# Adding the high and the low halves of the features in the same PSUM columns

## What was changed

The low half of each feature is added into the same 256 PSUM columns as the high half. For each mask block there are two matmuls of 256 columns instead of one of 512, one per half, with the same mask block as weights. `post` then reads `ps_a` once instead of twice, and its steps are counted to 6 instead of 7.

```diff
                 for kk in range(f * HK, (f + 1) * HK):
                     for b in range(2):
-                        last = nc.tensor.matmul(ps_a[e][:, :], m[:, kk, b, :], g[:, 2 * kk + b, :],
-                                                start=(kk == 0 and b == 0), stop=(kk == NK - 1 and b == 1))
+                        for part in range(2):
+                            last = nc.tensor.matmul(ps_a[e][:, 0:D], m[:, kk, b, :],
+                                                    g[:, 2 * kk + b, part * D:(part + 1) * D],
+                                                    start=(kk == 0 and b + part == 0),
+                                                    stop=(kk == NK - 1 and b + part == 2))
...
-                STEPS = 7
+                STEPS = 6
...
                 link(nc.vector.scalar_tensor_tensor(x1[:, e, :], ps_a[e][:, 0:D], deg[:, 2:3], own[:, e, :],
                                                     ALU.mult, ALU.add), 4)
-                link(nc.vector.scalar_tensor_tensor(x1[:, e, :], ps_a[e][:, D:2 * D], deg[:, 2:3], x1[:, e, :],
-                                                    ALU.mult, ALU.add), 5)
                 nc.vector.scalar_tensor_tensor(x1[:, e, :], x1[:, e, :], 0.0, xt[:, e, :], ALU.max, ALU.add
                                                ).then_inc(x1_ready, 1)
```

More of the change, by code:

```diff
@@ L1001, in post @@
                 dve.wait_ge(x1_ready, t + 1)
-                link(nc.vector.bn_stats(stats1[:, :], x1[:, e, :]), 6)
+                link(nc.vector.bn_stats(stats1[:, :], x1[:, e, :]), 5)
                 if not isinstance(t, int) or t >= 1:
@@ L1007, in post @@
                 dve.wait_ge(std1_ready, t + 1)
-                link(nc.vector.reciprocal(rstd1[:, :], std1[:, :]), 7)
+                link(nc.vector.reciprocal(rstd1[:, :], std1[:, :]), 6)
                 nc.vector.scalar_tensor_tensor(shift1[:, :], mv1[:, 0:1], -1.0, rstd1[:, :], ALU.mult, ALU.mult
```

## What the kernel has to compute

```python
h = relu(layernorm(x))
# first layer
mask = (adj > 0)
deg = sum(mask, axis=1)
agg = mask @ h / maximum(deg, 1.0)
out = concat([h @ W_self + b_self, agg @ W_nb + b_nb]) @ W_comb + b_comb
x = x + relu(out)
# second layer: attention over the same graph, 4 heads
h = relu(layernorm(x))
x = x + elu(softmax(where(mask | eye, leaky_relu(sl + sr), -inf)) @ (h @ W))
```

## Where the time went without the edit

| | |
|---|---|
| time, median of 3 runs | 886.37 us (883.03 to 889.32) |
| profiled execution: time / span | 884.81 us / 883.2 us |
| TensorE busy over the span | 824.4 us (93%) |
| VectorE busy | 727.9 us (82%) |
| ScalarE busy | 688.8 us (78%) |
| waits of TensorE before turn_h1 for ScalarE, 80 to 384 us | 13.3 us in 17 waits, the longest 3.5 us |
| DMA share of time, 100 to 382 us | 0.76 |
| granted TensorE clock, 100 to 380 us | 0.99 of full speed |

### Its profile

One profiled execution on the slowest core, in us unless ns is written; L12 is line 12 of the kernel. 1 busy time (PEld: TensorE's weight loads), 2 busy tenths in 40 slices (PEclk: granted clock), 3 DMA queues, 4 the chain that ended last, 5 costly groups with the idle time before them and its releaser, 6 DMA issues.

```text
span 883.2 us, 26730 instructions
## 1 busy us (share of the span) xinstructions
PE 824.4 (93%) x10276; PEld 658.7 (75%) x10276; DVE 727.9 (82%) x1403; ACT 688.8 (78%) x966; POOL 154.4 (17%) x221
## 2 busy tenths in 40 slices
PE   3998899999999999869899999999999999999996
PEld 3444455555555555449899999999999999899996
DVE  3897587777778777587888999888999889998885
ACT  3676557676666666488999989899989999898993
POOL 0111355454546463300000000000000000000000
PEclk9999899999999999979999999999999999999999
DMA  7346768778787878640041011221101410111011
GB/s 220 119 142 218 276 244 299 294 288 306 286 303 280 308 278 304 102 105 26 0 95 48 0 48 48 46 49 48 48 0 47 95 48 0 47 47 48 0 24 36
DMA packets 74907, 115.33 MB, mean 131 GB/s; under 512 B 55584, under 2 KB 57504, under 8 KB 66688
## 3 DMA queue, kind: packets, MB, share of 16 engines
q1 hardware_dynamic: 67504, 94.19, 32.3%
q0 software_dynamic: 7376, 20.85, 7.7%
HBM read 98.17 MB, written 16.85 MB: 130 GB/s over the span
## 4 chain that ended last, share of the span: by engine, by line
PE 57%; DVE 19%; ACT 9%; issue 7%; DMA 5%; DVEq 1%; SPq 1%; ACTq 0%
PE ps_a L576 11%; PE ps_x L639 10%; PE ps_t L639 10%; PE ps_a L639 10%; PE ps_w L639 5%; PE ps_h L639 5%; DMA stage<-in_adj 5%; ACT stage L787 5%; DVE stage L1069 3%; DVE bits L961 3%; PE ps_x L534 1%; DVE stage L1059 1%; DVE mT L1080 1%; PE ps_t L562 1%; PE ps_a L534 1%
## 5 line engine op out<-in xcount | busy, mean ns | idle before, releaser
L576 PE MATMUL ps_a<-g,mT 128*128 128x512 f16 x1024 | 235.2, 384 | 2.5 <-DVE mT L972 2.5
L787 ACT ACTIVATE stage<-bits,sr 128x1024 int8<-128x1024 f32 x192 | 205.8, 1160 | 11.3 <-PE ps_w L639 10.9
L787 ACT ACTIVATE stage<-rows,sr 128x1024 int8<-128x1024 f32 x192 | 204.5, 1165 | 5.2 <-PE ps_w L639 5.1
L576 PEld LDWEIGHTS ps_a<-g,mT 128*128 128x128 fp8e4 x1024 | 101.1, 99 | 112.9 <-issue 7.8
L727 ACT ACTIVATE junk<-bits 128x2048 uint8<-128x2048 uint8 x64 | 122.3, 1910 | 68.1 <-DVE bits L961 63.3
L1069 DVE SCALAR_TENSOR_TENSOR stage<-stage,mask 128x1024 int32<-128x1024 int32 x128 | 156.1, 1219 | 19.2 <-ACT stage L787 19.0
L1080 DVE TENSOR_SCALAR mT<-stage 128x1024 int32<-128x1024 int32 x128 | 88.0, 687 | 29.1 <-PE ps_w L639 28.6
L639 PE MATMUL ps_x<-g,stage 128*128 128x130 f16 x1024 | 79.6, 220 | 14.8 <-DVE late L1121 10.6
L961 DVE TENSOR_SCALAR bits<-stage 128x2048 uint8<-128x2048 int32 x64 | 78.8, 1262 | 11.2 <-DMA stage<-in_adj 11.0
L639 PE MATMUL ps_t<-g,stage 128*128 128x130 f16 x1024 | 80.9, 220 | 0.1
L639 PE MATMUL ps_a<-g,stage 128*128 128x130 f16 x1024 | 80.6, 221 | 0.0
(11 more groups left out here) (144 smaller groups left out, 1284.5 us busy)
## 6 DMA issues: line engine op xcount, KB each, us to landing
stage<-in_adj SPq DMA_DIRECT2D x64, 1024.0 KB, 6.7
mask<-in_x SPq DMA_DIRECT2D x16, 256.0 KB, 2.7
own_scratch<-mask POOLq DMA_DIRECT2D x16, 256.0 KB, 3.0
rows<-in_x POOLq DMA_DIRECT2D x32, 128.0 KB, 3.1
rows<-own_scratch POOLq DMA_DIRECT2D x32, 128.0 KB, 5.4
x_scratch<-late POOLq DMA_DIRECT2D x32, 128.0 KB, 2.1
bits<-s_scratch SPq DMA_DIRECT2D x8, 512.0 KB, 4.6
rows<-s_scratch SPq DMA_DIRECT2D x8, 512.0 KB, 5.1
```

The costliest lines, as they stand in the source:

```text
L576: last = nc.tensor.matmul(ps_a[e][:, :], m[:, kk, b, :], g[:, 2 * kk + b, :], start=(kk == 0 and b == 0), stop=(kk == NK - 1 and b == 1))
L787: nc.scalar.activation(sign_bytes(sgn, k, b), srow[gr % 2], ACT.Sign, bias=sr[:, 2 * k + b, H + gr // NS:H + gr // NS + 1]).then_inc(act_s ...
```

## Expected

TensorE was taken to pace the first layer once its wait vanished: 0.39 - 0.16 = 0.23 us a pair, 3.5 us over 15 pairs, plus about 0.5 us at the last tile, giving 883 us, range 878 to 889.

## Timing with the edit

Run time stayed within half a per cent, down by 0.48%.

The kernel with the change takes 884.2 us (median of 19 runs, 879.17 to 887.68) against 886.66 us before (19 runs); the ratio is 0.9952, with a 95% interval of 0.9934 to 0.9971. That is 4.3 us less (2.6 to 5.9 us), worked out as the ratio's distance from 1 times 886.66 us. The two medians by themselves lie 2.5 us apart, the means of the same runs 4.3 us (887.87 and 883.61). The profiled execution took 881.77 us, its span 880.2 us.

The account below looks back on a forecast made before the run.

Parts of the forecast that it names:

- The wait, and the cap on the gain: First layer, TensorE before the turn of h1: the 0.39 us wait per pair vanishes, and no more than that comes back.
- The price of a matmul: First layer's sums on TensorE: each matmul costs some 2.4 ns beyond its columns, so 0.16 us more a pair.
- The strongest counter-case: First layer's sums: 115 ns per 256-column matmul, 7.36 us a tile instead of 6.90, 895 us; slower by over 1%: 0.07.
- Hidden weight loads and accumulation in place: First layer's matmuls on TensorE: each weight load is hidden, and accumulating back to back into the same columns doesn't stall.
- The sum: First layer: 0.39 - 0.16 = 0.23 us a pair, 3.5 us over 15 pairs, and about 0.5 us at the last tile.
- The count of 15: First layer: 15 pairs of tiles were each taken to gain 0.23 us, 3.5 us together.
- Adjacency may take some of it back: First layer: the long waits for loads of adjacency stay and may take back some of the gain; no size given.

## Looking back

### Why the prediction was right

The main cause, outright: the change takes one read of PSUM, 0.52 us, out of the chain of VectorE and ScalarE for which TensorE waited 0.39 us in a pair of tiles before it turned the normalized features (h1), and TensorE pays 0.16 us of that back with 64 more matmuls a pair. With only the read removed a pair went from 17.81 to 17.43 us and the kernel to 0.9901 of its time (0.9864 to 0.9938). With only the matmuls split it went to 17.89 us and 1.0025 (0.9995 to 1.0054); that is 0.08 us and not 0.16 us more, because the other half fell into the wait, which shrank to 0.31 us. Both together gave 17.59 us and 0.9952 (0.9934 to 0.9971).

- **The wait, and the cap on the gain.** The forecast was that the wait of 0.39 us vanishes and that no more than it comes back, since TensorE is then never idle. After the change both tiles of a pair take 8.80 and 8.79 us, where they took 8.71 and 9.10. Taking a further operation of 0.7 us off VectorE in every second tile (some 0.4 us net, since another operation grew) left the pair at 17.59 us, which shows the cap. The 0.52 us saved in each of 32 tiles, 16.6 us of VectorE, were never to be had.
- **The price of a matmul.** The forecast was 2.4 ns for each beyond its columns, so 0.16 us a pair, read from two rates of the trace before: 216 ns for 512 columns, and 56 ns for 130 columns in the second layer. Measured: 32 matmuls of 256 columns step 3.49 us, 109.1 ns each, against 106.7 ns at 2.4 GHz; 16 of 512 stepped 3.45 us. Split once more, 64 of 128 columns step 3.57 us, 55.8 ns each against 53.3. The strongest counter-case, 115 ns for 256 columns, did not come about. The Trainium skill, "TensorE: Matmul & The Clock Gate", section "Wait — 56ns, not 53.3ns?", says that a warm matmul takes its columns at 2.4 GHz and a fixed 2.5 ns or so; these three sizes agree.
- **Hidden weight loads and accumulation in place.** Twice as many loads did not slow TensorE: their busy time went from 101.1 to 201.8 us while a group grew by 0.04 us, which is what 16 more matmuls cost at 2.4 ns each. With the halves in separate columns a group also stepped 3.49 us, so that adding into the same columns back to back cost nothing that its step shows.
- **The sum.** The forecast was 0.23 us a pair, 3.5 us over 15 pairs, and 0.5 us at the last tile. An undisturbed pair gained 0.22 us. From the turn of the tile before the last to that of the last, the step went from 7.66 to 7.19 us, 0.47 us less (TensorE before, then after):

```profile
372.25 0.38 PE L586 MATMUL ps_h<-ident,late 128*128 128x128 f32 x2
...
379.91 0.44 PE L586 MATMUL ps_h<-ident,late 128*128 128x128 f32 x2 [3.14 <-ACT late L737]
...
370.28 0.38 PE L589 MATMUL ps_h<-ident,late 128*128 128x128 f32 x2
...
377.47 0.44 PE L589 MATMUL ps_h<-ident,late 128*128 128x128 f32 x2 [2.63 <-ACT late L740]
```

With 15 pairs that makes 3.8 us, inside the measured 2.6 to 5.9. The count of 15 is generous: in the trace before, 12 pairs ended in the short wait, the other three in waits of 0.73 to 2.23 us. With 12 pairs it is 3.1 us, also inside.

- **Adjacency may take some of it back.** In two tiles of the profiled execution it did, as a whole not. From 80 to 384 us VectorE's comparison of the mask waited 13.6 us for adjacency against 11.0 us before. Twice such a stretch put a wait back before the turn; timeline of all engines after the change:

```profile
129.15 1.56 DVE L964 TENSOR_SCALAR bits<-stage 128x2048 uint8<-128x2048 int32 x1 [0.51 <-DMA stage<-in_adj]
...
130.63 0.97 DVE L1024 TENSOR_TENSOR mask<-mask,diag 128x128 int32 x1
130.82 1.25 POOL L442 COPY mask<-mT 128x512 int32 x2
...
135.67 0.44 PE L589 MATMUL ps_h<-ident,late 128*128 128x128 f32 x2 [0.67 <-ACT late L740]
```

The comparison starts 0.51 us late and takes 1.56 us instead of 1.23, the or behind it 0.97 us instead of 0.69; TensorE then waits 0.67 us. But the waits of more than 0.5 us before the turn came to 8.7 us in all, against 10.7 us before, and from its first sums to the second layer's first matmul the layer took 302.0 us instead of 307.5. That is 5.5 us less, more than the sum, while what lies ahead of the layer took 3.0 us more in this execution. The long waits fall at other tiles in each execution, mostly near the start and the end of the layer. How much of the 4.3 us they hold on average can't be read from one profile of each kernel, and it stays open.

### What to carry to other kernels

An operation on an engine that is not the bottleneck is worth what the bottleneck waits for it, no more: read that wait tile by tile, because here only every second tile had one. Splitting a matmul into two of half the columns costs a fixed few nanoseconds each (2.3 to 2.5 ns here, for 512 to 128 columns), which can be read from any stretch of the same trace with another size, and it is worth it where it saves a pass over PSUM on a chain that is waited for. The gain here is the difference of two numbers of similar size, 0.38 us and 0.16 us a pair, so that both have to be measured to the hundredth.

### What the runs showed that was not expected

Two of VectorE's operations, both with two inputs from SBUF, slowed down where they met GpSimd's copy of the mask: the ReLU with the residual and the bitwise-or that sets the self edges. After the change the ReLU (L1000) starts 0.52 us earlier than before and in 13 of the 32 tiles meets that copy:

```profile
264.08 1.17 POOL L442 COPY mask<-mT 128x512 int32 x2
264.13 0.48 DVE L998 SCALAR_TENSOR_TENSOR late<-ps_a,deg,rows 128x256 f32<-128x256 f32 x1 [0.26 <-DVE deg L989]
...
264.65 0.89 DVE L1000 SCALAR_TENSOR_TENSOR late<-late,rows 128x256 f32<-128x256 f32 x1
```

It then takes 0.89 us instead of 0.43, while the operation before it, one of whose inputs is in PSUM, keeps its 0.48 us beside the same copy. That gives back most of the 0.52 us in those tiles. Over the layer the ReLU took 19.6 us instead of 14.6, which is more than the 3.4 us by which the fall of VectorE's busy time (12.1 us) missed 15.5 us (32 x 0.484). Here it cost nothing, since TensorE didn't wait in those tiles. With the matmuls split once more, into 128 of 128 columns a tile, the copy also met the bitwise-or, in the chain that TensorE waits for: the or's median time rose from 0.69 to 1.51 us, and a wait came back. The Trainium skill, "SBUF — State Buffer", section "Who interferes with whom", says that a VectorE instruction with two SBUF inputs contends with a GpSimd instruction that reads SBUF; the trace agrees, with the numbers above.
